# Silu on ScalarE in test-time training, two load queues in the rotary stage, and a layer's first norm computed in the layer ahead

### What is the reference?

```python
x = x + _layernorm(layer(_layernorm(x, axis=-1), ...), axis=-1)      # eight times

# second layer, its attention
h = _layernorm(x, ln_w, ln_b)
h = causal_depthwise_conv(h, conv_w)                                 # 3 taps
q, k, v = split(h @ attn_w, 3)                                       # 16 heads
q = q * cos + _rotate_half(q) * sin
k = k * cos + _rotate_half(k) * sin
...
# seventh layer: the MLP is trained on the tokens of a sequence as they come
def _mlp(params, h):
    W1, b1, W2, b2 = params
    return jax.nn.silu(h @ W1 + b1) @ W2 + b2
def loss_fn(params, k_t, v_t):
    return jnp.mean((_mlp(params, k_t) - v_t) ** 2)
def step(params, kvt):
    k_t, v_t = kvt
    g = jax.grad(loss_fn)(params, k_t, v_t)
    return tuple((p - LR * gp for p, gp in zip(params, g))), None
params, _ = jax.lax.scan(step, (W1, b1, W2, b2), (k, v))
return _mlp(params, x @ W_Q)
```

### What does the change do?

It has three parts. (1) In `learn` ACT computes Silu directly, for the hidden values in both orientations, where it computed tanh and DVE made the product; the factors of 2 and 4 that this left in the weights go; the 16 chunks of the first pass are written out instead of looped. (2) In `rotary_qkv` both norms are applied by ACT (`NormOnAct`), the rope table is loaded ahead of the pads, and the loads of Q are issued by ACT, after the next block's hT, instead of by SP. (3) The first `Front` of a layer's first block is computed in the last block of the stage ahead, six times: the PSUM bank of the transposes is now allocated once (`M.front_bank`), the last block of a layer runs the front of tile `NB % NB = 0`, and the next layer's own first front is replaced by `carried_*`, which only raise the semaphores.

```diff
@@ -165,21 +165,25 @@
 class Front:
 
 
-    def __init__(self, S, pad=0, hT=None):
+    def __init__(self, S, bank, pad=0, hT=None):
         self.norm = Norm(S, "front")
         self.pad = pad
         self.hT = hT if hT is not None else S.sb("hT", [P, pad + BL])
-        self.bank = S.ps("front_bank", [P, BL])
+        self.bank = bank
         self.turned = S.sem("front_turned")
         self.ready = S.sem("front_ready")
 
+    def tile(self, M, i):
+        b = i % NB if isinstance(i, int) else i
+        return lambda j: M.X[:, b * TB + j, :]
+
     def stats(self, dve, M, own, i):
-        self.norm.stats(dve, M, own, lambda j: M.X[:, i * TB + j, :])
+        self.norm.stats(dve, M, own, self.tile(M, i))
 
     def apply(self, dve, M, own, i, after=None):
         if after is not None:
             dve.wait_ge(self.turned, after)
-        self.norm.apply(dve, own, lambda j: M.X[:, i * TB + j, :], i)
+        self.norm.apply(dve, own, self.tile(M, i), i)
         dve.sem_inc(self.norm.done, 1)
 
...
@@ -197,6 +201,17 @@
         act.wait_ge(self.turned, i + 1)
         dst = self.hT[:, self.pad:self.pad + BL] if dst is None else dst
         act.copy(dst, self.bank[:, :]).then_inc(self.ready, 1)
+
+    def carried_dve(self, dve):
+
+        dve.sem_inc(self.norm.var, 1)
+        dve.sem_inc(self.norm.done, 1)
+
+    def carried_pool(self, pool):
+        pool.sem_inc(self.norm.inv, 1)
+
+    def carried_pe(self, pe):
+        pe.sem_inc(self.turned, 1)
 
 
...
@@ -586,8 +602,9 @@
 
     with ExitStack() as ctx:
         S = Scratch(nc, ctx, "l1a")
-        outer, inner = Norm(S, "outer"), Norm(S, "inner")
-        turnP = S.ps("turnP", [P, BL])
+        outer, inner = NormOnAct(S, "outer"), NormOnAct(S, "inner")
...
@@ -620,25 +637,24 @@
         with nc.Block() as block:
             @block.sync
             def _(sp):
+                sp.dma_start(rope[:, :, :], M.rope_in).then_inc(s_rope, 16)
                 for x, (dst, row) in enumerate(((M.KT, 1), (M.QT, 0))):
                     for e in range(2):
                         sp.dma_start(dst[SLOT * e + NTERM:SLOT * e + SLOT, :, :],
                                      M.pads[row:row + 1, :, :].broadcast_to([SLOT - NTERM, HP, T])).then_inc(M.s_pad, 16)
-                sp.dma_start(rope[:, :, :], M.rope_in).then_inc(s_rope, 16)
                 for i in range(NB):
-                    for x, dst, terms in ((1, M.KT, KTERMS), (0, M.QT, QTERMS)):
-                        sp.wait_ge(s_lo, 2 * i + x + 1 if x == 0 else 2 * i + 2)
-                        sp.wait_ge(s_mid, 2 * i + x + 1)
-                        for j, n in enumerate(terms):
-                            for e in range(2):
-                                sp.dma_start(dst[SLOT * e + D * j:SLOT * e + D * j + D, :, cols(i)],
-                                             part[SLOT * e:SLOT * e + SLOT, i % 2, x, n, :]).then_inc(M.s_ld[i], 16)
+                    sp.wait_ge(s_mid, 2 * i + 2)
+                    sp.wait_ge(s_lo, 2 * i + 2)
+                    for j, n in enumerate(KTERMS):
+                        for e in range(2):
+                            sp.dma_start(M.KT[SLOT * e + D * j:SLOT * e + D * j + D, :, cols(i)],
+                                         part[SLOT * e:SLOT * e + SLOT, i % 2, 1, n, :]).then_inc(M.s_ld[i], 16)
 
             @block.tensor
             def _(pe):
                 def begin(i):
                     pe.wait_ge(inner.done, i + 1)
-                    turn(pe, M, turnP, inner.out).then_inc(s_turned, 1)
+                    turn(pe, M, turnP, hn).then_inc(s_turned, 1)
 
                 begin(0)
...
 
+                def outer_apply(i):
+                    outer.act(act, x_tile(i), u_tile(i), i)
+
+                def inner_apply(i):
+                    inner.act(act, u_tile(i), lambda j: hn[:, j, :], i)
+
+                def high(i, x):
+                    act.wait_ge(s_rot, 2 * i + x + 1)
+                    act.copy(part[:, i % 2, x, 0, :], rot[:, x, :]).then_inc(s_hi, 1)
+
+                def middle(i, x):
+                    act.wait_ge(s_rest, 2 * i + x + 1)
+                    act.copy(part[:, i % 2, x, 1, :], rest[:, x, :]).then_inc(s_mid, 1)
+
+                outer_apply(0)
+                inner_apply(0)
                 begin(0)
                 for i in range(NB):
+                    more = i + 1 < NB
+                    if more:
+                        outer_apply(i + 1)
                     if i >= 2:
                         act.wait_ge(M.s_ld[i - 2], N_LD)
-                    for x in range(2):
-                        act.wait_ge(s_rot, 2 * i + x + 1)
-                        act.copy(part[:, i % 2, x, 0, :], rot[:, x, :]).then_inc(s_hi, 1)
-                        if x == 0:
-                            act.wait_ge(s_vP, i + 1)
-                            act.wait_ge(s_zero, 1 if i < 2 else 2)
-                            act.copy(M.Vg[:, i * TB:(i + 1) * TB, :, 0:D],
-                                     vP[:, :, :].rearrange("p t (h d) -> p t h d", h=H)).then_inc(s_v, 1)
-                        act.wait_ge(s_rest, 2 * i + x + 1)
-                        act.copy(part[:, i % 2, x, 1, :], rest[:, x, :]).then_inc(s_mid, 1)
-                    if i + 1 < NB:
+                    high(i, 0)
+                    act.wait_ge(s_vP, i + 1)
+                    act.wait_ge(s_zero, 1 if i < 2 else 2)
+                    act.copy(M.Vg[:, i * TB:(i + 1) * TB, :, 0:D],
+                             vP[:, :, :].rearrange("p t (h d) -> p t h d", h=H)).then_inc(s_v, 1)
+                    high(i, 1)
+                    if more:
+                        inner_apply(i + 1)
+                    middle(i, 0)
+                    middle(i, 1)
+                    if more:
                         begin(i + 1)
+                    act.wait_ge(s_mid, 2 * i + 1)
+                    act.wait_ge(s_lo, 2 * i + 1)
+                    for j, n in enumerate(QTERMS):
+                        for e in range(2):
+                            act.dma_start(M.QT[SLOT * e + D * j:SLOT * e + D * j + D, :, cols(i)],
+                                          part[SLOT * e:SLOT * e + SLOT, i % 2, 0, n, :]).then_inc(M.s_ld[i], 16)
 
             @block.gpsimd
...
@@ -756,27 +790,22 @@
                 own.wait()
                 dve.sem_inc(s_hist, 1)
                 outer.stats(dve, M, own, x_tile(0))
-                outer_apply(0)
-                inner.stats(dve, M, own, u_tile(0))
-                inner_apply(0)
-                dve.wait_ge(s_rope, 16)
+                inner_stats(0)
                 for i in range(NB):
                     more = i + 1 < NB
                     conv(i)
                     if more:
                         outer.stats(dve, M, own, x_tile(i + 1))
+                    if i == 0:
+                        dve.wait_ge(s_rope, 16)
                     rotate(i, 0)
                     rotate(i, 1)
+                    if more:
+                        inner_stats(i + 1)
                     split(i, 0)
-                    if more:
-                        outer_apply(i + 1)
+                    split(i, 1)
                     low(i, 0)
-                    split(i, 1)
-                    if more:
-                        inner.stats(dve, M, own, u_tile(i + 1))
                     low(i, 1)
-                    if more:
-                        inner_apply(i + 1)
 
 
...
@@ -1300,6 +1329,7 @@
     with ExitStack() as ctx:
         S = Scratch(nc, ctx, "l1d")
         inner, tail = Norm(S, "inner"), Tail(S)
+        coming = Front(S, M.front_bank, hT=M.front_bank)
         turnP = S.ps("turnP", [P, BL])
         gP = [S.ps(f"gP{k}", [P, BL]) for k in range(2)]
...
@@ -1373,6 +1403,8 @@
                     down(NE - 1)
                     if more:
                         logits(i + 1)
+                    else:
+                        coming.pe(pe, M, 0)
 
                 begin(0)
...
@@ -1408,6 +1440,7 @@
                     tail.pool(pool, M, i - 1)
                     inner.pool(pool, M, i + 1)
                 tail.pool(pool, M, NB - 2)
+                coming.pool(pool, M, 0)
                 tail.pool(pool, M, NB - 1)
 
...
@@ -1455,6 +1488,10 @@
                                 tail.apply(dve, M, own, u_tile(i - 1), i - 1)
                             if e == 2 and c == 2 and more:
                                 inner.stats(dve, M, own, u_tile(i + 1))
+                            if e == 2 and c == 2 and not more:
+                                coming.stats(dve, M, own, 0)
+                            if e == 3 and c == 0 and not more:
+                                coming.apply(dve, M, own, 0)
                             if e == 3 and c == 0 and more:
                                 dve.wait_ge(s_turned, i + 1)
...
@@ -2539,12 +2576,27 @@
         def steps(eng, c, NI, n0, k0, q0, body):
 
             body(Step(c, 0, NI, n0, k0, q0, 0, first=True))
-            with eng.Fori(0, (NI - 3) // 2) as m:
```

(166 more changed lines are left out.)

67 lines of the change are left out of this document (32 added, 35 removed).

### What did one profiled run look like?

The page is one execution under the profiler, slowest core; times in us unless marked ns, Lnnn a source line. Parts: engine busy times, 40 slices in busy tenths (PEclk is TensorE's granted clock), DMA queues, the critical chain, the costliest instruction groups (busy, mean ns, idle before and its releaser), DMA issues. The chain is left out here.

```text
span 1901.0 us, 26102 instructions
## 1 busy us (share of the span) xinstructions
PE 1300.9 (68%) x8946; PEld 750.1 (39%) x8946; DVE 1165.5 (61%) x2770; ACT 589.9 (31%) x1295; POOL 338.4 (18%) x390
## 2 busy tenths in 40 slices
PE   1332242789989976799969753577644888888757
PEld 0111121223333322466633332244433677777625
DVE  6888374899999910254433278668565666666544
ACT  1111010468877886122212120011112222222122
POOL 4555110000000000000001022233211222322311
PEclk9955565889999999699989877698857888888869
DMA  3000544000000001000000000000000000000000
GB/s 122 0 1 0 89 55 78 2 2 2 3 2 2 2 2 38 31 1 0 1 1 0 1 1 0 1 1 0 1 0 0 1 0 0 0 0 0 0 1 22
DMA packets 12714, 21.80 MB, mean 11 GB/s; under 512 B 1105, under 2 KB 11666, under 8 KB 12050
## 3 DMA queue, kind: packets, MB, share of 16 engines
q1 hardware_dynamic: 12626, 20.67, 5.0%
HBM read 13.12 MB, written 1.05 MB: 7 GB/s over the span
## 5 line engine op out<-in xcount | busy, mean ns | idle before, releaser
L1198 DVE TENSOR_REDUCE l1b_max_parts<-l1b_ringA 128x2 f32<-128x1024 f32 (+4 forms) x288 | 315.7, 1158 | 22.6 <-PE l1b_ringA L1036 14.8
L1148 ACT ACTIVATE l1b_probs<-l1b_ringB 128x512 f32<-128x512 f32 x384 | 208.4, 595 | 54.5 <-PE l1b_ringB L1065 50.0
L1127 PE MATMUL l1b_oP<-l1b_probs,l_v_ones 128*32 128x256 f32 (+2 forms) x2176 | 165.4, 394 | 6.7 <-ACT l1b_probs L1158 1.4
L161 PE MATMUL l_front_bank<-weights,l_front_out 128*128 128x128 f32 x96 | 21.5, 365 | 139.1 <-DVEq L183 81.8
L470 POOL TENSOR_TENSOR l_prod<-l_pr,l_qkv 128x2048 f32<-128x2048 f32 x16 | 86.2, 5388 | 71.2 <-ACT l_pr L425 71.2
L1465 DVE TENSOR_TENSOR l1d_act<-l1d_silu,l1d_vP 128x512 f32<-128x512 f32 x64 | 43.7, 687 | 76.2 <-ACT l1d_silu L1395 74.8
L1065 PE MATMUL l1b_ringB<-l_qT,l_kT 64*128 64x512 bf16 x384 | 77.0, 397 | 19.0 <-ACT l1b_probs L1148 15.1
L1036 PE MATMUL l1b_ringA<-l_kT,l_qT 64*128 64x512 bf16 x384 | 76.8, 409 | 12.2 <-DVE l1b_max_parts L1198 10.4
L1127 PEld LDWEIGHTS l1b_oP<-l1b_probs,l_v_ones 128*32 128x32 f32 x2176 | 48.3, 109 | 72.1 <-ACT l1b_probs L1148 39.0
L2611 ACT COPY l6b_E<-l6b_etP 128x128 f32<-128x128 f32 x80 | 21.2, 265 | 172.0 <-PE l6b_etP L2573 172.0
L1395 ACT ACTIVATE l1d_silu<-l1d_gP 128x512 f32<-128x512 f32 x64 | 38.2, 597 | 114.1 <-PE l1d_vP L1366 114.1
(11 more groups left out here) (414 smaller groups left out, 3008.4 us busy)
## 6 DMA issues: line engine op xcount, KB each, us to landing
l_kT<-l_parts SPq DMA_DIRECT2D x48, 64.0 KB
l_qT<-l_parts SPq DMA_DIRECT2D x48, 64.0 KB
weights<-in_w_dram SPq DMA_DIRECT2D x1, 2759.0 KB, 11.9
l1a_rope<-in_rope_dram SPq DMA_DIRECT2D x1, 2048.0 KB
l_expert_weights<-in_experts_w_dram SPq DMA_DIRECT2D x1, 2048.0 KB, 7.6
l_kT<-in_pads_dram SPq DMA_DIRECT2D x2, 512.0 KB, 9.4
l_qT<-in_pads_dram SPq DMA_DIRECT2D x2, 512.0 KB, 17.6
l_expert_weights<-in_experts_w_dram SPq DMA_DIRECT2D x1, 1024.0 KB, 9.6
```

What stands on the lines that cost most here:

```text
L1127: last = pe.matmul(oP[32 * j:32 * j + 32, a:b], M.Vg[:, kt, g * GH + j, :], PT[:, kt % TB, j, a:b], start=kt == 0, stop=kt == TB * qc + TB ...
L1148: last = act.activation(PT[:, k % TB, 2 * p + e, :], src[:, :], ACT.Exp, scale=scale)
L1198: dve.tensor_reduce(dst, src, AX.X, ALU.max).then_inc(s_max, 1)
```

### How long did it take before?

| | |
|---|---|
| median of 3 runs | 1903.46 us (1898.97 to 1904.16) |
| profiled execution, its own time | 1902.73 us |
| its span in the trace | 1901.0 us |
| busy PE / DVE / ACT / POOL | 1300.9 / 1165.5 / 589.9 / 338.4 us |
| granted clock of PE, mean | 0.832 |
| rotary stage | its first load is issued at 206.50 us, the last block's loads of Q from 314.20 us |
| last layer | from 1843.32 us |

### Did it help?

The kernel now needs 4.4% less time.

The kernel takes 1815.38 us, median of 4 runs (1809.34 to 1829.68), against 1901.22 us before in the same comparison: a ratio of 0.9559, 95% interval 0.9501 to 0.9618. The profiled execution took 1815.11 us, its span is 1813.2 us (before 1901.0).

A forecast was written before the change was run, and what follows sets the result against it. The prediction took hops between engines in short dependent chains, not a full engine, as what counts. Training 35 us, rotary stage 35 us and carried norms 20 us make 90 us off 1903: 1812 us, between 1786 and 1840.

The forecast's parts named there:

- 35 us for training: Test-time training, 80 steps: Silu replaces VectorE's product, about 0.3 us for 64 steps and 1.0 us for 16 first ones.
- 35 us for the rotary stage: Rotary stage: earlier rope table, norms on ScalarE and Q in ScalarE's queue together save 35 us.
- 20 us for the carried norms: Start of six layers: 5.05 us norm moves under the block ahead; 20 of 30 us counted where VectorE sets the pace.
- The hops themselves: Training: VectorE's product between ScalarE and the next matmul, 0.29 us, or 0.83 us in a chunk's first step, goes.
- 14.6 us of waiting for the rope table: Rotary stage: first convolution waits 14.6 us for the rope table, which now goes first in the queue.
- 4 us a block for three blocks: Rotary blocks, following at 19.9 us: norms on ScalarE and Q in its queue, estimated 4 us less for three blocks.
- 8 us for a second queue: Rotary stage, after the last block: 8 us less; one queue needed 7.8 us for Q alone, issuing ScalarE now pays.
- The rival: Training: Silu and Tanh in different tables, two 1.28 us loads a step add 205 us, near 2,020 us; slower 0.05.

### Why was the prediction right, and which of its terms were not?

The forecast was 1812 us, and 1815.4 us was measured. Its sum of 90 us was made of 35 us for training, 35 us for the rotary stage and 20 us for the carried norms. The two traces give 52 us, 17 us (23 at the stage's end, of which the attention gives 6 back) and about 19 us. So the total is near by luck: training was forecast 17 us too small and the rotary stage 18 us too large.

**Main cause: training gives 52 of the 88 us, and Silu on ScalarE is most of it.** From its first hidden values to its last weight update training took 325.4 us before and 273.2 us after. With Silu alone new in training (chunks looped and VectorE's end-of-chunk wait as before, the rest of the change kept) it took 283.3 us, 42 us less than before; a chunk took 17.82 us on average against 20.39 us. The other 10 us belong to the wait, which the change drops: with the wait dropped and the chunks still looped training took 272.9 us (one trace each, and with Silu alone the clock changed from chunk to chunk). In whole kernels that is 1828.9 us with Silu alone, 1815.3 us with the wait dropped too, and 1815.4 us with the full change. Writing the chunks out adds nothing to that, though in the kernel before, alone, it was worth 20.6 us (1882.9 against 1903.5 us): it shortened the same gap between chunks in another way.

**The hops themselves were sized well.** The forecast took 0.3 us from 64 steps and 1.0 us from the 16 first ones, 35 us. In the traces a step at full clock goes from 3.16 to 2.84 us, and from a chunk's first hidden values to its second step 4.67 us become 3.62 us. With three later steps of a chunk this makes 2.0 us a chunk, or 32 us; the last step gains nothing, for the reason below.

**What was left out: the clock and the gap.** Before, PE stood idle 1.31 us ahead of a chunk's first transpose and 0.94 us behind it, fell to the lower clock (1.2 GHz, a granted clock of 0.50 in the profile) and returned to the higher (2.4 GHz, 1.00) only within the second step, 7.5 us after the chunk's first hidden values. Now the idle is 0.67 us; the clock still falls, but it is up again about 3.6 us after the first hidden values. The second step goes from 4.12 to 2.84 us, of which 0.32 us is the hop and 0.96 us the clock: 15 us over 16 chunks. The mean granted clock of training rises from 0.83 to 0.90. And from the last update matmuls to the next hidden values 2.44 us become 1.78 us, 10.6 us over 16 chunks. Something is given back: at a chunk's end a VectorE operation (z) now runs beside GpSimd's first one and takes 0.79 us instead of 0.28 us, on the path; the stretch from the last step's first matmul to the update grows by 0.22 us. Per chunk: -1.05 (first step), -1.28 (second), -0.32 twice, +0.22, -0.66, which is the 3.4 us between 20.48 and 17.06 us, the steady values.

Whether the clock belongs to Silu or to the gap is not settled. With the shorter gap and no Silu the first two steps of a chunk took 7.55 to 8.83 us, against 8.79 us before. With Silu and the long gap they took 6.5 to 7.8 us in eleven chunks; in the last five of the 16 the granted clock stayed at 1.00 and they took 5.6 us. In the 48 chunks of the three traces that have both Silu and the shorter gap they took 6.5 to 6.6 us each time. So both together make the early return regular, but the length of the idle alone does not decide: 1.31 us of it left the clock up in five chunks, and 0.67 us did not keep it up in the full change. There the first step still takes 3.62 us against 2.75 us with the clock up, so 0.9 us a chunk is left to win. How to keep the clock up is not shown.

**The rotary stage was taken for a chain of blocks, and its loads are one stream.** The forecast gave 14.6 us of waiting for the rope table, 4 us a block for three blocks and 8 us for a second queue. The loads of K and Q, once begun, run without a pause before and after, at a DMA share of 0.56 of the 16 engines: from 248 to 326 us before, from 235 to 316 us after. So an earlier first load is what helps. Moving the one line that loads the rope table brought the first load from 247.8 to 235.4 us and gave 11.7 us alone (1891.8 us). With the norms on ScalarE besides, forecast at 12 us, the experts start 0.3 to 5.2 us earlier than with that line alone in four traces, 3.5 us in the one of them that has a single queue.

The failed step is the second queue. Putting Q's loads back on SyncE's queue cost nothing (1814.9 against 1815.4 us). What the queue was to overlap was not the 7.8 us of issuing but the transfers behind it: the 96 loads were issued over 64 to 71 us in three traces with two queues and over 70 us in the one with one queue, and the stream ended at 316 to 326 us with two and at 314 us with one. The Trainium skill has this in its page "DMA: Bandwidth & Descriptors", section "Issuing engines are not separate DMA queues": a second issuing engine saves only the time to initiate a DMA, as both end on the same 16 engines. The traces agree: the same DMA share of 0.56 to 0.57, and 66 to 74 GB/s over the first 64 us from two queues against 77 from one.

That the stage ends 23 us earlier and the attention then loses 6 us is the same thing seen later. The timeline of PE after, early in the attention:

```profile
314.43 0.61 PE L1065 MATMUL l1b_ringA<-l_kT,l_qT 64*128 64x512 bf16 x2 [0.53 <-DVE l1b_max_parts L1227]
317.41 0.61 PE L1099 MATMUL l1b_ringB<-l_qT,l_kT 64*128 64x128 bf16 x8 [2.37 <-DMA l_qT<-l1b_neg_max_rows]
```

The issuing ends at 299 us, the barrier opens, but the loads land until 316 us, and a small load that the attention issues at 311.5 us comes in behind them. Before, this load held nothing up. The clock was also lower in the 25 us from the attention's first row maximum, 0.51 granted against 0.65; what each of the two costs was not separated. Both came with the second queue: from its first row maximum to the experts the attention took 461 to 465 us in the three traces with two queues, at a granted clock of 0.50 to 0.55 in the first 25 us; it took 459.2 us with Q's loads back on SyncE's queue, at 0.66, and 457.5 us before.

**The carried norms** were forecast at 20 of 30 us, as VectorE pays for them where it sets the pace. The starts of five layers between the experts and training give 17.0 us (16.6 to 17.1 in the other traces that have them), and the answer with the last layer 1.7 us. The unevenness shows in the stretches: in the long convolution the first input rows came 4.9 us closer to the layer's set-up, the start of the keys and values only 0.3 us closer to the layer ahead of it (from that layer's last write of x but one), where the carried norm sits in front of the tail on VectorE. This term was read from the traces alone; no run undid it.

**The rival** of two table loads a step did not come: the trace after has no table load in training, and Silu takes 0.28 us, as tanh did.

### What carries over to other kernels?

Where a short loop has an idle gap in which PE falls to the lower clock, a hop taken out can bring more than its own time; read the granted clock chunk by chunk before and after, since here the length of the gap alone did not tell what the clock would do. An engine's wait for its own last result at a loop's end is cheap to look for: here dropping it gave 10 us. Before giving DMAs a second queue, look at the DMA share over the stretch: if it is level while the issuer pauses, the transfers set the pace, and an earlier first load is what helped here. Two edits that shorten the same gap do not add up, so test each with the other undone. And read a stage of DMAs in more than one execution: here its end differed by 7 us between traces of the same code.

### What did the hardware show that was not expected?

- A wait of VectorE for its own last result and a loop's end cost little apart and much together. From the start of the last weight update to the start of the next chunk's first operation: 0.21 us with the loop and no wait, 0.37 us with the wait and no loop, 0.86 us with both (1609.10 to 1609.96), and 0.20 us with neither.
- The same loads issued from two queues moved fewer bytes in a second than from one, at the same DMA share: 74, 70 and 66 GB/s in three traces with two queues, 77 with one, over the first 64 us of the stream. Why was not looked into.
- PE's clock does not follow the length of the idle alone: in one run it stayed at 1.00 through five chunks with an idle of 1.31 us in each, and in the full change it fell in an idle of 0.67 us.
- The loads of 64 KB use about half of the DMA engines' time, whoever issues them: a share of 0.56 from 248 to 326 us before, 0.57 after with two queues, 0.56 with one. The Trainium skill, page "DMA: Bandwidth & Descriptors", section "Why a DMA increments its semaphore by 16 and not by 1", says that a DMA is spread over the largest number of engines up to 16 that divides the slowest dimension of both sides. These loads write 8 partitions each, which by that rule makes 8 engines, an estimated share of 0.50. The share of 0.56 is near that, but no run changed the shape.
